# A routed mixture-of-experts stage: gathers twelve tiles ahead in place of eight, f16 activation straight from PSUM, down projection two tiles behind in place of three

## The diff under test

Twelve gathers are issued at the start and the gather of tile i + 12 follows the scatter of tile i; the ring of gathered tiles has 16 places (moved to the unused half of `on`), that of outputs 8 (moved to `rope`). The f16 activation of a tile comes from a second GELU that reads the PSUM bank, in place of a copy of the f32 one in SBUF, so the bank is free only after both; VectorE's subtraction follows one step earlier. LAG is 2, so rdown of tile i stands right behind rup of tile i + 2.

```diff
-LAG = 3
-NW, NG, NY, NR, NX = 3, 8, 4, 4, 4
+LAG = 2
+NW, NG, NY, NR, NX = 3, 16, 8, 4, 4
+AHEAD = 12
...
-        gathered = rope[:].rearrange("p a s -> p (a s)").rearrange("p (n d) -> p n d", n=NG)
+        gathered = on_words[:, 4 * S:8 * S].rearrange("p (n d) -> p n d", n=NG)
...
-        ry = cf[:].rearrange("p (n d) -> p n d", n=NY)
+        ry = rope[:].rearrange("p a s -> p (a s)").rearrange("p (n d) -> p n d", n=NY)
...
-                    for i in range(NG):
+                    for i in range(AHEAD):
                         gather(i)
...
-                    if i + NG < TILES:
-                        helper_filled(pool, helper_of["gathered", i // 2])
-                        gather(i + NG)
+                    if i + AHEAD < TILES:
+                        if i + AHEAD >= NG:
+                            helper_filled(pool, helper_of["gathered", (i + AHEAD - NG) // 2])
+                        gather(i + AHEAD)
...
                     if i >= NR:
                         act.wait_ge(sem("rlow_made"), i - NR + 1)
-                    eng.activation(rhid[:, i % NR, :], small[:, score_bank[at[key]["st"]], :], ACT.Gelu_apprx_tanh)\
-                       .then_inc(sem("st_read"), 1)
-                    for k in ([i - 1] if i else []) + ([i] if i == TILES - 1 else []):
-                        act.wait_ge(sem("st_read"), routed_up(k))
-                        if k >= NR:
-                            act.wait_ge(sem("mx_filled"), routed_down(k - NR))
-                        copy(rhigh[:, k % NR, :], rhid[:, k % NR, :]).then_inc(sem("rhigh_made"), 1)
+                        act.wait_ge(sem("mx_filled"), routed_down(i - NR))
+                    bank = small[:, score_bank[at[key]["st"]], :]
+                    eng.activation(rhid[:, i % NR, :], bank, ACT.Gelu_apprx_tanh).then_inc(sem("rhid_made"), 1)
+                    eng.activation(rhigh[:, i % NR, :], bank, ACT.Gelu_apprx_tanh).then_inc(sem("st_read"), 1)
...
-                    for k in ([i - 2] if i >= 2 else []) + ([i - 1, i] if i == TILES - 1 else []):
-                        dve.wait_ge(sem("rhigh_made"), k + 1)
+                    for k in ([i - 1] if i else []) + ([i] if i == TILES - 1 else []):
+                        dve.wait_ge(sem("rhid_made"), k + 1)
+                        dve.wait_ge(sem("st_read"), routed_up(k))
                         eng.tensor_tensor(rlow[:, k % NR, :], rhid[:, k % NR, :], rhigh[:, k % NR, :], ALU.subtract)\
                            .then_inc(sem("rlow_made"), 1)
```

## The computation

```python
router_probs = jax.nn.softmax(jnp.einsum('bsd,de->bse', x, gate_w) + gate_b, axis=-1)
expert_values, expert_indices = jax.lax.top_k(router_probs, k=TOP_K)      # TOP_K = 2, E = 8
expert_values = expert_values / (jnp.sum(expert_values, axis=-1, keepdims=True) + 1e-09)
h = jax.nn.gelu(jnp.einsum('bsd,edi->bsei', x, ew1) + eb1)                # D = 128, I = 512
all_outputs = jnp.einsum('bsei,eid->bsed', h, ew2) + eb2
weights_E = (one_hot * expert_values[..., None]).sum(axis=2)
moe_out = jnp.einsum('bse,bsed->bsd', weights_E, all_outputs)
return x + _mlp(x, sh_w1, sh_b1, sh_w2, sh_b2) + moe_out
```

## Baseline

| | |
|---|---|
| time, median of 3 runs | 1226.99 us (1222.31 to 1229.34) |
| the profiled execution | 1221.52 us, span 1219.7 us |
| busy over the span | PE 82%, DVE 64%, ACT 58%, POOL 29% |
| start of the first and of the last transpose of a routed tile (L1548) | 1049.3 and 1191.0 us |
| TensorE busy from 1130 to 1140, 1140 to 1150, 1150 to 1160 us | 5.91, 5.18, 5.60 us of 10 |
| its granted clock in these three | 0.83, 0.83, 0.83 |
| end of the last scatter's issue, last store of the result | 1201.8 us, then the sums to the end |

### Profiler output for the unedited kernel

The page is one execution under the profiler, slowest core; times in us unless marked ns, Lnnn a source line. Parts: engine busy times, 40 slices in busy tenths (PEclk is TensorE's granted clock), DMA queues, the critical chain, the costliest instruction groups (busy, mean ns, idle before and its releaser), DMA issues.

```text
span 1219.7 us, 23964 instructions
## 1 busy us (share of the span) xinstructions
PE 994.1 (82%) x8098; PEld 531.8 (44%) x8098; DVE 784.9 (64%) x1869; ACT 703.1 (58%) x1277; POOL 348.7 (29%) x375
## 2 busy tenths in 40 slices
PE   3999888988999788999978888988789984675553
PEld 1122222223554455777644222222267762575552
DVE  3777788864454677776667887888266538532225
ACT  1465676866566566788843786777654443433321
POOL 5000202021000554566532522153100000444542
PEclk8587799979999799999988998999899987788887
DMA  6030102001110000010010220221000000454446
GB/s 218 1 96 5 53 10 70 18 1 51 33 36 6 18 19 19 19 28 27 19 44 14 84 66 35 58 87 52 36 1 10 10 10 16 147 155 157 155 149 181
DMA packets 50441, 67.47 MB, mean 55 GB/s; under 512 B 6646, under 2 KB 33559, under 8 KB 50132
## 3 DMA queue, kind: packets, MB, share of 16 engines
q1 hardware_dynamic: 44948, 52.40, 14.3%
q0 software_dynamic: 5376, 13.54, 3.4%
HBM read 49.20 MB, written 17.24 MB: 54 GB/s over the span
## 4 chain that ended last, share of the span: by engine, by line
PE 52%; DVE 14%; issue 8%; ACT 4%; DMA 3%; POOL 2%; SPq 1%; DVEq 0%; POOLq 0%; ACTq 0%
PE pv L1406 7%; PE mx L1352 4%; PE small L1280 4%; PE small L1282 4%; PE small L1281 4%; DVE mneg L1707 3%; PE mx L1280 3%; PE mx L1282 3%; PE mx L1281 3%; PE small L1382 2%; PE small L1413 1%; DVE xn L1665 1%; PE small L1441 1%; PE mx L1501 1%; PE pv L1403 1%
## 5 line engine op out<-in xcount | busy, mean ns | idle before, releaser
L1162 ACT ACTIVATE pt<-small 128x512 f32<-128x512 f32 (+1 forms) x608 | 330.2, 598 | 181.6 <-PE small L1382 109.9
L1707 DVE TENSOR_REDUCE mneg<-mx 128x1 f16<-128x512 f32 x512 | 323.0, 685 | 81.2 <-PE mx L1352 79.6
L1352 PE MATMUL mx<-ks,qs 32*128 32x512 f16 x512 | 136.5, 420 | 49.1 <-DVE mneg L1707 31.8
L1406 PE MATMUL pv<-pt,va 128*32 128x512 f32 x1024 | 155.3, 682 | 3.2 <-ACT pt L1162 3.0
L1212 ACT ACTIVATE pt<-small,b 128x512 f32<-128x512 f32 x160 | 109.8, 688 | 71.8 <-PE small L1282 64.3
L1382 PE MATMUL small<-qm,ks 32*128 32x512 f16 x512 | 127.8, 410 | 7.0 <-ACT pt L1162 6.9
L1352 PEld LDWEIGHTS mx<-ks,qs 32*128 32x128 f16 x512 | 32.1, 92 | 231.3 <-issue 209.8
L991 POOL TENSOR_TENSOR rstd<-veps,minus_half 128x4 f32<-128x4 f32 x24 | 24.7, 1031 | 363.3 <-DVE veps L1654 363.3
L778 POOL TENSOR_TENSOR cross<-pt,cross 128x512 f16<-128x512 f32 x54 | 64.1, 1189 | 71.9 <-ACT cross L1085 41.9
L1280 PE MATMUL mx<-w2h,cross 128*128 128x128 f16 x432 | 81.7, 225 | 2.7 <-DVE mneg L1707 1.7
L1282 PE MATMUL mx<-w2h,cross 128*128 128x128 f16 x432 | 81.6, 225 | 0.0
(11 more groups left out here) (303 smaller groups left out, 2340.3 us busy)
## 6 DMA issues: line engine op xcount, KB each, us to landing
ks<-halves SPq DMA_DIRECT2D x26, 256.0 KB, 2.7
qs<-halves SPq DMA_DIRECT2D x26, 256.0 KB
qs<-planes SPq DMA_DIRECT2D x48, 128.0 KB, 2.2
planes<-ch SPq DMA_DIRECT2D x40, 128.0 KB, 2.3
w1f<-halves SPq DMA_DIRECT2D x13, 256.0 KB
w2f<-halves SPq DMA_DIRECT2D x13, 256.0 KB
w1f<-in_w SPq DMA_DIRECT2D x10, 256.0 KB, 2.7
w2f<-in_w SPq DMA_DIRECT2D x10, 256.0 KB, 2.6
```

The costliest lines, as they stand in the source:

```text
L1162: eng.activation(pt[0:rows, t % NPT, :], small[0:rows, score_bank[u], :], ACT.Exp, scale=scale)\
L1352: mm(mx[:, u % NMX, :], qs[r, slot_of[ph, n], tile(qt)], ks[r, ks_slot[ph, n], :], start=True, stop=True)\
L1406: last = mm(out, vals, pt[:, t, :], start=kt == 0, stop=kt == QT - 1)
L1707: eng.tensor_reduce(mneg[:, n % 2, qt, r:r + 1], mx[:, u % NMX, :], AX.X, ALU.max, negate=True)\
```

## On the chip

Change in run time: -4.3%.

The changed kernel takes 1173.78 us (median; 1171.66 to 1176.42) beside 1228.16 us (1222.31 to 1230.55) of the kernel before in all its runs with it: a ratio of 0.9565, 95% interval 0.9524 to 0.9606, or some 54 us less. The profiled execution took 1175.07 us.

The account below looks back on a forecast made before the run. Late gathers were taken to bound the routed tiles; without that wait, GpSimd and DMA take some back. Stage 38 us less, plus 1 us for lag, activation and drained tile: 1227 - 39 = 1188 us, range 1170 to 1209 us.

Parts of the forecast that it names:

- The cause: Routed tiles: gathers issued too late leave TensorE idle before a pair's transposes, 49.4 us in 15 waits, 8.2 us per pair.
- The credit given to the parts: Routed tiles: gathers issued four tiles further ahead, and one step earlier by the shorter lag, end the wait.
- TensorE's own work: Routed-tile stage: TensorE without the wait before transposes needs near 97 us.
- the next bound: Routed-tile stage: GpSimd at 100 us and DMA 70% or more full take back some of the 49.4 us.
- the prediction's stage: First transpose to end of last routed tile: about 147 us before, 110 us after, put at 38 us less.
- the idle term: Routed tiles: TensorE's wait before transposes goes; all of it would be 49.4 us, the stage 38 us less.
- some 55% busy: Routed-tile stage of about 147 us: the prediction's reading of TensorE's busy share before the change.
- The bound that took over: Routed tiles: GpSimd's gather and scatter need 2.6 us a tile, 100 us for 39 tiles.
- Waits for weights: Routed tiles: with weights only three tiles ahead and fuller DMA, some waits for them should appear; no separate size.
- The lag and the second activation: Routed tiles: second GELU costs ScalarE what the copy did, lag two leaves activation time; with one drained tile less, 1 us.

## Looking back

### Why the prediction was right, and where a term was too small

The prediction said 1188 us, in a range of 1170 to 1209 us, from 1227 us; 1173.8 us were measured. The direction, the cause and the range held; the sum was 14 us off, for the most part by a term that it did not have (the clock, below). That 1173.8 us lies in the range is in part luck: nothing in the range's working stood for that term.

**The cause: right.** The prediction said that TensorE's 49.4 us of idle time before the transposes of routed tiles is a gather issued too late: a round of down projection, copy to SBUF, scatter, gather and landing paid for every pair of tiles. With the gathers twelve tiles ahead and nothing else changed in the schedule, lag and activation as before, the stretch from the write of the list of source rows, which the first gather waits for, to the last scatter fell from 159.3 to 107.7 us and that wait from 49.4 to 9.7 us; with the wider rings alone, the gathers still eight ahead, the kernel took 1.002 times the time before (0.9973 to 1.0067) and the wait stayed at 48.8 us. So the main cause of the 54 us is when the gather is issued: it was too late, and the longer distance, or the shorter lag, issues it earlier.

**How the round works.** Transposes of pair q need the gather of tile 2q + 1, and at a distance of eight that follows the down projection of tile 2q - 7. Before, that down projection stood one step of TensorE (an up and a down projection) behind the transposes of pair q - 1, so a pair took a step plus the round: 2.0 + 6.0 us from the transposes at 1126.08 us to those at 1134.10, and 3.0 + 5.2 us from there to those at 1142.32. In the first of these rounds the copy of a tile's output starts at 1128.09 us, its scatter at 1128.66, the gather at 1130.42, and the transposes at 1134.10, 6.0 us in all:

```profile
1128.09 0.29 DVE L1926 COPY cf<-mx 128x128 f32<-128x128 f32 x1
...
1128.66 1.46 POOL L1073 DMA_INDIRECT routed<-cf,target  x1 [2.67 <-DVE cf L1926]
```

The lag of two alone puts that down projection right before the transposes of pair q - 1. Then two pairs share one round and TensorE's two steps for one pair: (6 + 2 x 2)/2 = 5 us a pair by this estimate. Seen were 5.0 to 6.4 us, with 7.6 us left of the 49.4 us of waits and 14.6 us of new ones for the operand of the down projection, and a stretch of 123.8 us (118.7 with the second activation). A distance two tiles greater at the old lag lets two pairs share one round and one step, (6 + 2)/2 = 4 us by this estimate, under what GpSimd needs for a pair (2 x 2.57 = 5.1 us), and the stretch is 112.2 us with ten ahead and 107.7 with twelve. Hence the parts don't add: each one alone brings the same bound down to near the next.

**The credit given to the parts: half right.** The prediction named both the four tiles and the shorter lag, but took the wait as the distance's work and the lag as a help. With the lag of two and the second activation, but the gathers eight ahead as before, the kernel took 1186.45 us, a ratio of 0.9653 (0.9561 to 0.9746): most of the gain too. It did not say that either nearly suffices.

**TensorE's own work: the step that was mis-sized.** The prediction let 49.4 us of waits go and gave 11 us back to "the next bound" (GpSimd at 100 us, DMA over 70% full), for a stage of 110 us in place of 147, counted from the first transpose. It held TensorE's own work at 97 us, before and after. In the traces, from the source list to the last scatter, TensorE's idle time fell by 38.5 us, about what the prediction's stage loses, but its busy time fell too, from 103.8 to 92.3 us with the same 1,334 matmuls. This is the clock. Granted were 0.87 of full speed over that stretch before and 0.92 after; from 1060 to 1110 us it is 0.86 and 0.99:

```profile
1060.00:1110.00 50.00, 34.74 (x471) 33.36 (x469) 16.84 (x40) 16.68 (x33) 26.05 (x26) 0.86 0.56 172
```

```profile
1060.00:1110.00 50.00, 48.12 (x770) 46.21 (x768) 28.60 (x67) 30.58 (x60) 39.03 (x37) 0.99 0.89 275
```

(the first is the kernel before, the second the changed one). In the same 50 us stand 770 matmuls in place of 471. Before, TensorE idled 1.0 to 4.9 us in front of 15 of the 20 pairs, and for part of the work behind it ran at 1.2 GHz, where matmuls of 128 columns start 0.10 to 0.11 us apart. The first line is the window around them, with a granted clock of 0.50:

```profile
1103.40:1104.00 0.60, 0.60 (x8) 0.60 (x7) 0.39 (x2) 0.04 (x1) 0.00 (x0) 0.50 0.01 3
```

```profile
1103.47 0.31 PE L1280 MATMUL small<-ch,ks 128*128 128x128 f16 x1
1103.58 0.31 PE L1281 MATMUL small<-cl,ks 128*128 128x128 f16 x1
```

After, with no such hole from 1057 to 1101 us, at 2.4 GHz (granted 1.00), they start 0.05 to 0.06 us apart. Again the window stands first:

```profile
1075.00:1075.80 0.80, 0.80 (x18) 0.80 (x16) 0.77 (x2) 0.63 (x2) 0.58 (x1) 1.00 0.94 323
```

```profile
1075.08 0.22 PE L1281 MATMUL mx<-qs,va 128*128 128x128 f16 x1
1075.14 0.22 PE L1279 MATMUL mx<-qs,va 128*128 128x128 f16 x1
1075.19 0.22 PE L1280 MATMUL mx<-qs,va 128*128 128x128 f16 x1
```

The Trainium skill, "TensorE: Matmul & The Clock Gate", section "Wait — 56ns, not 53.3ns?", has 106.7 ns and 55.6 ns for the two levels at 128 columns; these rows agree.

By the idle term alone (38.5 us) the time would be 1228 - 39 = 1189 us, the forecast; the 11.5 us of the clock, which the sum lacked, bring it to 1178 us. The 4 us that are left stay open. They are within what varies without the change: ahead of the stage all kernels do the same, and yet the source list is written between 1038.6 and 1050.0 us in the eight traces.

Two readings of the prediction were off without moving the sum. It called TensorE some 55% busy over the 147 us; that holds from 1130 to 1160 us, and over the whole it was 94.8 of 146.7 us, 65%. And 147 - 110 is 37 us, not 38. Its 97 us of work are 147 less the waits, so neither enters by more than 1 us.

**The bound that took over: right in kind.** The forecast put GpSimd's 39 gathers and 39 scatters at 2.6 us a tile, 100 us. In the changed kernel it goes at 2.57 us a tile, 5.1 us a pair, back to back for most of a stretch of 108.6 us. TensorE first eats the tiles in stock, with hardly a wait before the transposes, at 4.6 us a pair on average from 1060 to 1101 us; then waits come back, and it takes 5.1 us a pair on average up to 1131 us:

```profile
1083.16 0.22 PE small L1547 x2
1087.85 0.23 PE small L1547 x2
1092.29 0.37 PE small L1547 x2
...
1116.41 0.22 PE small L1547 x2
1121.50 0.41 PE small L1547 x2
1126.40 0.41 PE small L1547 x2
```

With a memset of 0.54 us more on GpSimd per tile, which slows it by 0.41 us a tile, the stretch grew by 9.5 us of a possible 16; the rest went into the 6.5 us that GpSimd had stood waiting for outputs, of which 0.2 us were left. Its pace is the larger part of what sets the end now. Of the 10.1 us that TensorE still waits before transposes, 4.6 us are one wait at 1139.91 us, and no run shows what ended it.

**Waits for weights: they came, but small.** The forecast had weights three tiles ahead come late in a fuller DMA. The DMA share rose from 0.50 to 0.74 of the stretch, but the waits of TensorE for weights are 2.5 us for `w2f`, 0.5 for `ks` and 0.3 for `qs`, 3.3 us beside 2.1 us before:

```profile
PE mx L1279 <- DMA w2f<-halves: 2.5, 1, 2.5
```

**The lag and the second activation: right for the two together.** The forecast said that they leave enough time for the GELU at this pace. The changed kernel has no wait of a down projection for its operand that counts. With the lag of two and the old copy there is one, 14.6 us in 21 waits; so the second activation is what frees the lag of two from that wait. With the gathers eight ahead that was worth 5.1 us of the stretch, read from one trace of each kernel. With the gathers twelve ahead the stretch is 107.7 us with the old lag and the copy and 108.6 us with both new parts, so there the traces show no gain of the two.

### What to carry to other kernels

Where an engine idles in front of a load that a ring releases, write down the round (what the load's issue follows, how long from there to landing) and the number of steps that it may span; then a greater distance and a shorter lag are two ways to the same gain, and are not to be added. Stop at the distance where the next engine's pace is reached: two tiles more took 47 us off the stretch here, the next two 4.5. And where regular holes go from TensorE's work, count the clock as well: the work behind the holes gets cheaper, here by 11.5 us beside 38.5 us of idle time.

### What the runs showed of the hardware

- An indirect DMA of 128 rows of 512 B holds GpSimd for 0.97 to 0.99 us (the medians of gathers and scatters; up to 1.5 us) and a gap of 0.30 us follows: two a tile, gather and scatter, are 2.57 us. A memset of 0.54 us put behind each gather slowed it by 0.41 us a tile, as it took 0.13 us of the gap.
- The landing of such a gather took longer where the DMA engines were busier: from 1052 to 1150 us the median was 3.0 us at a DMA share of 0.52 (the kernel before), 3.4 us at 0.67 (lag of two with the second activation, eight ahead), 3.7 us at 0.70 (lag of two alone) and 4.2 us at 0.80 (the changed kernel). No run changed the share alone. The Trainium skill, "DMA: Bandwidth & Descriptors", section "Anatomy of one DMA — SWDGE (gpsimd) path", puts a DMA of this path at a fixed 2.0 us or so plus its bytes over 436 GB/s; an estimate from that page is 2.2 us for 64 KB. The shortest gather here took 2.4 us, 0.2 us above it, and the medians lie well above.
